# Softmax attention with its batch loop written out, and two PSUM copies moved one exponential ahead

### What is the reference?

```python
# B, S = 4, 1024; 16 heads, 16 wide
scores = jnp.einsum('bqhd,bkhd->bhqk', qq, kk) * scale
scores = jnp.where(causal[None, None], scores, jnp.finfo(scores.dtype).min)
probs = jax.nn.softmax(scores, axis=-1)
y = jnp.einsum('bhqk,bkhd->bqhd', probs, v).reshape(B, S, H)
```

### What was edited?

The five `Fori` loops of the softmax attention become Python loops, so every engine gets all four batches as straight code with constants in its waits. On ScalarE both copies of `psO` move from behind the second exponential of their step to behind the first; their steps (1 and 5) stay.

```diff
 # sync
-        with sp.Fori(0, B - 1) as b:
+        for b in range(B - 1):
 # gpsimd
-        with pool.Fori(0, B - 1) as b:
+        for b in range(B - 1):
 # vector
-        with dve.Fori(0, B - 1) as b:
+        for b in range(B - 1):
 # scalar
                     nc.scalar.activation(pt[:, k % 3, j, 0:n], psB[(k * GH + j) % 3][:, 0:n], ACT.Exp).then_inc(e_ready, 1)
-                    if j == 1 and k == 1 and not (first and g == 0):
+                    if j == 0 and k == 1 and not (first and g == 0):
                         copy_y(b, g - 1, 1)
-                    if j == 1 and k == 5:
+                    if j == 0 and k == 5:
                         copy_y(b, g, 0)
...
-        with act.Fori(1, B - 1) as b:
+        for b in range(1, B - 1):
 # tensor
-        with pe.Fori(1, B - 1) as b:
+        for b in range(1, B - 1):
```

### Where does the old version spend its time?

One profiled execution on the slowest core, in us unless ns is written; L12 is line 12 of the kernel. 1 busy time (PEld: TensorE's weight loads), 2 busy tenths in 40 slices (PEclk: granted clock), 3 DMA queues, 4 the chain that ended last, 5 costly groups with the idle time before them and its releaser, 6 DMA issues. The chain is left out here.

```text
span 1739.7 us, 27499 instructions
## 1 busy us (share of the span) xinstructions
PE 1494.4 (86%) x8921; PEld 996.4 (57%) x8921; DVE 1014.1 (58%) x1799; ACT 743.8 (43%) x1770; POOL 321.9 (19%) x399
## 2 busy tenths in 40 slices
PE   6999999999986485679999999994968858999993
PEld 5677777777765243234444444442336747888882
DVE  6546445455442478657777667663405555667776
ACT  3512421421410343046766756763744423455543
POOL 3100100100101243000000000000006647504336
PEclk9999999999988788579999999997989869999997
DMA  4000100100101375643534423473035503535424
GB/s 136 25 25 1 48 24 0 48 24 0 49 1 43 98 257 165 159 121 69 101 77 87 95 67 80 94 243 72 14 111 171 179 18 122 170 105 159 147 91 137
DMA packets 119471, 158.06 MB, mean 91 GB/s; under 512 B 14348, under 2 KB 92556, under 8 KB 116284
## 3 DMA queue, kind: packets, MB, share of 16 engines
q1 hardware_dynamic: 113212, 139.77, 27.9%
q0 software_dynamic: 6144, 16.79, 3.1%
HBM read 89.97 MB, written 66.06 MB: 90 GB/s over the span
## 5 line engine op out<-in xcount | busy, mean ns | idle before, releaser
L1050 DVE TENSOR_REDUCE sm_mx<-sm_psMax 128x2 f32<-128x1024 f32 (+3 forms) x384 | 354.3, 954 | 191.0 <-PE sm_psMax L1137 96.2
L1103 ACT ACTIVATE pt<-sm_psS 128x512 f32<-128x512 f32 (+3 forms) x768 | 328.1, 494 | 205.0 <-PE sm_psS L1195 163.7
L1192 PE MATMUL sm_psS<-sm_qs,sm_ks 99*128 99x512 bf16 (+3 forms) x768 | 215.8, 334 | 42.2 <-DMA sm_qs<-sm_mt 35.5
L1137 PE MATMUL sm_psMax<-sm_ks,sm_qs 96*128 96x512 bf16 (+3 forms) x768 | 218.2, 348 | 26.1 <-DMA sm_vp<-v_rows 20.6
L1192 PEld LDWEIGHTS sm_psS<-sm_qs,sm_ks 99*128 99x128 bf16 x768 | 69.4, 98 | 215.1 <-ACT pt L1103 133.0
L1178 PE MATMUL sm_psO<-pt,sm_vp 128*32 128x512 f32 (+3 forms) x1536 | 164.2, 500 | 3.2 <-ACT sm_yb L1089 2.3
L1137 PEld LDWEIGHTS sm_psMax<-sm_ks,sm_qs 96*128 96x128 bf16 x768 | 73.4, 102 | 84.0 <-issue 27.1
L463 PE MATMUL psX<-xs,kf 128*128 128x257 f32 x512 | 116.0, 380 | 0.0
L515 PE MATMUL psX<-kx,qf 128*128 128x256 f32 x512 | 115.9, 389 | 0.0
L515 PEld LDWEIGHTS psX<-kx,qf 128*128 128x128 f32 x512 | 100.2, 197 | 14.8
L1140 PE MATMUL sm_psMax<-sm_mask,sm_ident 128*128 128x128 bf16 x512 | 108.5, 230 | 0.0
(11 more groups left out here) (254 smaller groups left out, 2832.7 us busy)
## 6 DMA issues: line engine op xcount, KB each, us to landing
x_slots<-sm_clear SPq DMA_DIRECT2D x2, 4864.0 KB, 24.4
ex_xg<-x_slots SPq DMA_DIRECT2D x76, 128.0 KB, 2.1
y_slots<-ex_y_rows SPq DMA_DIRECT2D x76, 128.0 KB
v_rows<-lp_vs SPq DMA_DIRECT2D x4, 2048.0 KB, 10.9
sm_vp<-v_rows SPq DMA_DIRECT2D x16, 512.0 KB
y_cols<-sm_yb SPq DMA_DIRECT2D x32, 256.0 KB, 2.4
rt_yT<-y_cols SPq DMA_DIRECT2D x8, 1024.0 KB, 7.0
k_parts<-lp_part SPq DMA_DIRECT2D x24, 256.0 KB, 2.4
```

The costliest lines, as they stand in the source:

```text
L1050: dve.tensor_reduce(mx[par][:, part, i, 2 * jj:2 * jj + 2], psA[u % 2][:, :, 0:w], AX.X, ALU.max).then_inc(max_used, 1)
L1103: nc.scalar.activation(pt[:, k % 3, j, 0:n], psB[(k * GH + j) % 3][:, 0:n], ACT.Exp).then_inc(e_ready, 1)
L1137: last = pe.matmul(psA[u % 2][:, a, 0:w], q[0:QK_ROWS, j, i * P:(i + 1) * P], kk[0:QK_ROWS, j, part * HALF:part * HALF + w], start=True, s ...
L1192: done = pe.matmul(psB[(k * GH + j) % 3][:, 0:n], ks[g][:, j, i * P:(i + 1) * P], qs[g][:, j, q0:q0 + n], start=True, stop=not diagonal)
```

### How fast was the old version?

| what | before |
|---|---|
| time, median of 3 | 1742.63 us |
| profiled execution | 1741.4 us, its span 1739.7 us |
| TensorE busy | 1494.4 us (86%) |
| VectorE busy | 1014.1 us (58%) |
| ScalarE busy | 743.8 us (43%) |
| interval between second-half stores within batch 0 | 31.43 us |
| the same from batch 0 to 1 | 31.74 us |
| TensorE's idle from 1180 to 1300 us, its wait for the row maxima's transfer | 24.9 us |

### What did the forecast say?

TensorE was taken to bound the softmax attention, with ScalarE waiting for its scores. From 1742.6 us, 6.1 for the jump, 0.3 for loop entry and 1.0 for the copies were subtracted, giving 1735.2 us, range 1732.5 to 1738.2 us.

### Faster or slower?

The edit saved 0.78% of the run time.

The changed kernel takes 1729.82 us (median of 4 runs, 1728.8 to 1732.0) against 1742.76 us before (4 runs, 1741.78 to 1744.12). The ratio is 0.9922, its 95% interval 0.9909 to 0.9936. That is 12.9 us less where 7.4 us were forecast.

The account below looks back on a forecast made before the run.

Parts of the forecast that it names:

- the loops' price: TensorE's jump from batch 1 to batch 2, hole plus slow clock: 6.05 us; entering the loop from batch 0: 0.3 us.
- the code behind the attention shift as a whole: Everything after the attention was to move as a block, with no gain of its own.
- This small term: Looped against written-out groups of the attention: straight code is fed fast enough and register arithmetic costs nothing.
- The copies' term: Moving each copy one exponential earlier gains 1 us of TensorE's 2.3 us idle for copies, mostly in the last batch.
- A second step: In the attention's loops, the jumps of engines other than TensorE lie in their slack; no size given.
- The way to slower: Second exponential behind a copy delays the next step's first score; all 32 copies cost 19.0 us, about 1755 us; slower 0.03.

### Why the prediction had the loops' price right and the copies' wrong

**The main cause.** 12.9 us were won (1742.76 to 1729.82 us, ratio 0.9922, 95% interval 0.9909 to 0.9936) where 7.4 us were forecast. In the trace the loops give 6.78 us and the copies 3.44 us over eleven groups of the attention: with the loops alone written out these took 345.76 us instead of 352.54 us, and with the copies moved as well 342.32 us. With the copies alone moved they took 349.81 us, so in that order the copies give 2.73 us and the loops 7.49 us. The last batch gives 0.9 us. The prediction had the code behind the attention shift as a whole, but 1.6 us were won there too; this code took 450.83 to 455.19 us in eight profiles, and whether the change has a part in the 1.6 us stays open.

**The loop's price was right.** The prediction read 6.05 us for the jump from the distances of the stores around it, and 0.3 us for entering the loop. With the loops alone written out 6.78 us came back. The last 0.4 us are the 0.07 us by which each looped group was longer than a written-out one (31.50 against 31.43 us), which the prediction set to nothing. This small term depends on the engine: with TensorE's loop alone in place the looped groups took 31.06 us, less than the 31.12 us without any loop, and with only the other engines' loops they took 31.30 us on average (31.12 us in batch 0, where ScalarE doesn't loop). The 6.05 us can be rebuilt from the windows view of the kernel before (length; busy times; then the granted clock):

```profile
1010.60:1016.92 6.32, 5.82 (x32) 2.71 (x33) 3.05 (x3) 3.58 (x8) 0.00 (x0) 0.60 0.01 4
1016.92:1019.50 2.58, 2.58 (x18) 0.93 (x17) 0.79 (x2) 0.75 (x2) 0.00 (x0) 0.65 0.27 102
```

TensorE stood 2.75 us on issue, and then the clock averaged 0.60 for 6.32 us and 0.65 for 2.58 us, so an estimate is 2.75 + 0.40 x 6.32 + 0.35 x 2.58 = 6.18 us. After its hole TensorE thus ran for a while at 1.2 GHz, and by this estimate that cost more than the hole.

What moved during the hole is seen in the DMA view of the kernel before, from 1007 to 1009 us, just behind the branch (packets, MB, share of 16 engines):

```profile
q8 instruction: 1, 0.02, 3.0%
q14 instruction: 1, 0.01, 1.4%
```

Instructions were being fetched while nothing else moved. With TensorE's loop alone in place a q8 packet came into its hole too (between 1006.0 and 1006.5 us), and with only the other engines' loops there were two q14 packets and none of q8 from 1006 to 1012 us. This fits what the Trainium skill says in "Runtime: NRT & Kernel Launch", section "Instruction fetch mechanics": a branch to code outside the pages that the sequencer holds has to fetch that page before it goes on. The trace agrees as far as it goes, with 2.75 to 3.14 us of TensorE and 4.59 us of ScalarE on issue behind their jumps. But q8's packet took 0.96 us (3.0% of 16 engines' 2 us), which doesn't fill the 2.75 us, and no run here changed the fetch alone. So what sets the hole's length is not shown.

**The copies' term was mis-sized, and this is the step that failed.** The prediction took the idle time listed for TensorE's matmuls and the copied tile, 2.3 us, placed most of it in the last batch, and counted 1 us. That left almost nothing for the groups before the last batch. Measured: 3.44 us over eleven of these groups, and 0.91 us in the last batch. Two things were missing. First, the list leaves out short idle times. The page of the kernel before has 3.2 us of idle time before the matmuls of the weighted sums, of which 2.3 us are listed with the copy:

```profile
L1178 PE MATMUL sm_psO<-pt,sm_vp 128*32 128x512 f32 (+3 forms) x1536 | 164.2, 500 | 3.2 <-ACT sm_yb L1089 2.3
```

In its looped batches, from 900 to 1140 us, no matmul has a listed wait for the copies. Yet TensorE's timeline has a gap of 0.12 us, from 949.01 to 949.13 us, ahead of a weighted sum in step 1:

```profile
948.79 0.22 PE L1140 MATMUL sm_psMax<-sm_mask,sm_ident 128*128 128x128 bf16 x1
949.13 1.06 PE L1178 MATMUL sm_psO<-pt,sm_vp 128*32 128x512 f32 x8
```

For such copies the tile's view names the weight loads, in a row beside the one that the prediction used:

```profile
  PEld sm_psO L1178: 5.0, 15
```

With the loops alone written out the same view names no weight load, and 3.8 us of the matmuls at 16 sums, so neither row is the price by itself.

Second, matmul rows overlap, so that idle time understates a delay. In the changed kernel the row ahead of this sum ends at 947.70 us and the sum begins at 947.63 us, 0.07 us earlier. The Trainium skill says in "Perfetto Trace Analysis", section "Tensor Engine Instruction (MATMUL, LD_WEIGHTS)", that a matmul's recorded end is an estimate. The trace agrees in so far as these rows overlap; no run here shows the true ends.

The delay is read without these ends from the start of the last matmul ahead of a sum to the start of the sum. With the loops alone written out it is 0.40 us in step 1 and 0.21 us in step 5, and with the copies moved as well 0.15 us in both. So a group lost 0.25 us and 0.06 us to its two copies, of which the rows show 0.18 us as idle time; over eleven groups that makes 3.4 us. That the copies set this time is shown by moving them the other way: with the loops written out and the copies behind the third exponential the kernel took 1752.57 us instead of 1735.79 us, and TensorE idled 17.5 us for them at 31 weighted sums.

**A second step failed without hurting the sum.** The prediction held that the other engines' jumps lie in their slack. With TensorE written out and the other loops put back the kernel took 1739.94 us against 1730.46 us for the changed kernel beside it. ScalarE stood 4.59 us on issue at its jump, and TensorE, with its three score banks full, waited 3.28 us for it. What failed is ScalarE's part, as another passage shows: from batch 0 to batch 1 SyncE, GpSimd and VectorE jump back too, while ScalarE only enters its loop, and that group took 0.32 us more than its neighbours (31.44 against 31.12 us). In the kernel before the jumps of TensorE and ScalarE fell on the same moment, and ScalarE's lasted longer:

```profile
1010.81 0.22 PE L1195 MATMUL sm_psS<-sm_mask_t,sm_ident 128*128 128x128 bf16 x1
...
1011.87 2.06 ACT L1103 ACTIVATE pt<-sm_psS 128x512 f32<-128x512 f32 x4 [4.63 <-PE sm_psS L1195]
```

The profile puts ScalarE's 4.63 us down to TensorE's score, but the row that completes the first score ends at 1011.03 us, 0.84 us before ScalarE began, and 4.63 us is about the 4.59 us that ScalarE stood on issue when TensorE had no loop. TensorE's jump alone cost 4.66 us, ScalarE's (with the others, which still looped) 5.06 us, and all together 6.05 us. That the sum was not touched is luck: the change takes all loops out at once. With the copies moved, taking out TensorE's loop alone shortened the eleven groups by only 0.70 us (349.81 to 349.11 us), so such a change would have been forecast 5 us too good.

**The way to slower did not come.** The prediction named 19 us more if all 32 copies delayed, through the second exponential now behind them, the next step's first score. The waits of the score matmuls for exponentials, as listed, fell instead, from 1.8 to 1.3 us in all.

**The range** (1732.5 to 1738.2 us) around 1735.2 us was too narrow below. With 4.35 us for the copies in place of 1 us, and 6.78 us for the loops in place of 6.35 us, the sum would have been about 1731.5 us. The rest down to 1729.82 us is about the size of the 1.6 us won in the code behind the attention, whose time differs by over 4 us between profiles.

### What carries over to other kernels?

Price a loop's jump from the distance of a periodic event on both sides of it, which holds the hole and the slow clock behind it, and remember that jumps of several engines at one place hide one another: taking out one may win almost nothing (here 0.70 us of 7.49 us). For a wait of TensorE do not stop at the listed idle time of the matmuls: read the weight loads' beside it, and compare the distance from start to start with that of a step that has no such wait. An operation that frees a buffer for the bottleneck belongs early in its engine's order if its inputs allow it; here one place was worth 0.16 us a copy forward on average (0.25 us in one step, 0.06 us in the other) and 0.45 us back.

### What was not expected of the hardware?

ScalarE lost more at its jump than TensorE did (4.59 us on issue against 2.75 to 3.14 us). And a hole of about the same length was followed by different stretches at the lower clock: after 2.75 us idle 3.4 us of work were lost to the clock (0.40 x 6.32 + 0.35 x 2.58), after 2.99 us idle, with TensorE's loop alone in place, only 1.7 us (0.25 x 3.00 + 0.28 x 3.47). These 1.7 us of difference, less the 0.24 us that the hole was longer, are about the 1.4 us by which TensorE's jump alone cost less than all jumps together. Why the stretches differ is not shown.
